# A fused token, attention and int8 block on eight cores: group norm with a wide variance product and a reciprocal root on ACT, all gates ahead of it, and new orders

## The diff under test

- Variance of y: one product with a 128x128 matrix of head blocks of ones, in y's transposed layout and 256 columns wide, in place of two products of 4 columns. ACT takes the reciprocal root of it over 128x256 and DVE multiplies y by it; power, widening and spreading go.
- Weight and bias of the norm are applied by POOL (`affine_y`, two halves), and DVE multiplies by the gate (`gate_y`). Weighing of y and of the gate on ACT goes.
- All eight Silu gates come ahead of one table load, and the roots of the second norm are on ACT as well.
- y and its variance have two banks in turn. Outputs, state updates and q/k transposes share one bank (`bank_t`), where before q/k transposes had their own.
- The weights of q and k are loaded from ACT's queue; the gate's weights come ahead of the rotation tables, which are loaded by tile. Identity and causal mask are made by POOL instead of loaded.
- ACT copies three score banks for POOL to mask, DVE one (two and two before). DVE normalises the first two tiles. The mean of the residual rides as a 257th column. `add_state` keeps all states. POOL multiplies the scales of the second norm; results are written over `h2`; DVE adds the result of tile 7 alone (6 and 7 before).
- 20 products of zeros ahead of the work (25 before), and new orders of steps on all engines.

```diff
-QK_RING = 4
-WARM_UP = 14
+DEEP = 4
+WIDE = D + 4
+WARM_UP = 20
+ACT_BANKS = 3
 
 GROUPS1 = ((0, 1), (1, 2), (2, 4), (4, 6), (6, 8))
-GROUPS2 = ((0, 2), (2, 4), (4, 6), (6, 7), (7, 8))
-TABLES = ((0, 1), (1, 2), (2, 4), (4, 8))
-POOL_END = 6
+NORM_ACT = (2, 3, 4, 5, 6, 7)
+DVE_RESULT = (7,)
+SHIFT_GROUPS = tuple(k for k, (first, end) in enumerate(GROUPS1) if any(first <= t < end for t in NORM_ACT))
 
...
 ORDER = {
     "tensor": """
+        transpose_x 0  project_qk 0  project_qk_rest 0  project_v 0  transpose_x 1  project_qk 1  gate_product 0
+        project_qk_rest 1  project_v 1  gate_product 1  transpose_x 2  transpose_qk 0  project_qk 2  transpose_x 3
+        project_v 2  project_qk_rest 2  transpose_qk 1  gate_product 2  transpose_x 4  project_v 3  project_qk 3
+        project_qk_rest 3  project_v 4  transpose_x 5  gate_product 3  project_qk 4  transpose_x 6  project_v 5
+        project_qk_rest 4  gate_product 4  return_rhs 0  gate_product 5  transpose_x 7  project_qk 5
+        project_qk_rest 5  project_v 6  gate_product 6  transpose_qk 2  project_v 7  gate_product 7  project_qk 6
+        scores 0  update 0  project_qk_rest 6  transpose_qk 3  scores 1  update 1  recall 1  scores 2  update 2
+        retain 0  retain 1  scores 3  variance 0  transpose_qk 4  project_qk 7  transpose_qk 5  variance 1
+        project_qk_rest 7  output 0  scores 4  recall 2  recall 3  update 3  retain 2  update 4  retain 3  update 5
+        variance 2  variance 3  transpose_qk 6  scores 5  output 1  transpose_q 0  recall 4  recall 5  update 6
+        retain 4  ffn 0  output 2  variance 4  scores 6  retain 5  transpose_q 1  transpose_qk 7  variance 5  ffn 1
+        output 3  recall 6  scores 7  retain 6  transpose_q 2  output 4  variance 6  ffn 2  recall 7  retain 7
+        output 5  transpose_q 3  variance 7  transpose_q 4  ffn 3  output 6  transpose_q 5  ffn 4  output 7  ffn 5
+        transpose_q 6  ffn 6  transpose_q 7  ffn 7""",
     "vector": """
+        centre_v 0  stats1 0  aggregate1 0  split_qk 0  normalise1 0  stats1 1  aggregate1 1  split_low 0  split_v 0
+        normalise1 1  rotate 0  stats1 2  split_low 1  stats1 3  aggregate1 2  aggregate1 3  stats1 4  aggregate1 4
+        shift1 2  rotate 1  stats1 5  split_low 2  aggregate1 5  stats1 6  split_low 3  aggregate1 6  shift1 3
+        rotate 2  stats1 7  split_low 4  aggregate1 7  rotate 3  shift1 4  split_low 5  quantise_rhs 0  split_low 6
+        rotate 4  centre_o 0  split_low 7  rotate 5  copy_masked 0  add_state 0  rotate 6  copy_masked 1
+        add_state 1  copy_masked 2  add_state 2  scale_y 0  gate_y 0  copy_masked 3  scale_y 1  residual 0  rotate 7
+        add_state 3  add_state 4  add_state 5  copy_masked 4  row_maximum 0  scale_y 2  gate_y 1  row_scale 0
+        row_inverse 0  copy_masked 5  gate_y 2  scale_y 3  residual 1  row_maximum 1  row_scale 1  add_state 6
+        row_inverse 1  dequantise 0  residual 2  row_maximum 2  row_scale 2  copy_masked 6  gate_y 3  scale_y 4
+        row_inverse 2  gate_y 4  dequantise 1  residual 3  scale_y 5  copy_masked 7  row_maximum 3  row_scale 3
+        row_inverse 3  gate_y 5  residual 4  row_maximum 4  row_scale 4  scale_y 6  row_inverse 4  dequantise 2
+        gate_y 6  residual 5  row_maximum 5  row_scale 5  scale_y 7  row_inverse 5  dequantise 3  gate_y 7
+        residual 6  row_maximum 6  row_scale 6  dequantise 4  row_inverse 6  residual 7  dequantise 5  row_maximum 7
+        row_scale 7  row_inverse 7  dequantise 6  dequantise 7  add_result 7""",
     "scalar": """
+        high_of_qk 0  high_of_v 0  high_of_g 0  split_high 0  split_high 1  copy_v 0  gate 0  normalise1 2
+        split_high 2  normalise1 3  copy_v 1  copy_qk 0  split_high 3  gate 1  copy_v 2  normalise1 4  normalise1 5
+        split_high 4  copy_v 3  gate 2  copy_v 4  split_high 5  normalise1 6  copy_qk 1  gate 3  split_high 6
+        rhs_rows 0  gate 4  normalise1 7  copy_v 5  gate 5  split_high 7  fetch_rhs 0  copy_v 6  gate 6  copy_v 7
+        copy_qk 2  gate 7  load_rsqrt 0  copy_scores 0  copy_qk 3  copy_scores 1  copy_scores 2  square_y 0
+        square_y 1  rstd_y 0  copy_qk 4  copy_scores 3  copy_qk 5  rstd_y 1  copy_scores 4  sum_squares 0
+        square_y 2  square_y 3  rstd2 0  rstd_y 2  copy_qk 6  rstd_y 3  quantise 0  copy_scores 5  copy_q 0
+        sum_squares 1  rstd2 1  quantise 1  square_y 4  rstd_y 4  sum_squares 2  square_y 5  copy_q 1  copy_qk 7
+        copy_scores 6  rstd_y 5  quantise 2  sum_squares 3  copy_scores 7  rstd2 2  square_y 6  copy_q 2  quantise 3
+        rstd_y 6  rstd2 3  sum_squares 4  quantise 4  rstd2 4  square_y 7  copy_q 3  rstd_y 7  copy_q 4  quantise 5
+        sum_squares 5  copy_q 5  rstd2 5  sum_squares 6  rstd2 6  quantise 6  sum_squares 7  copy_q 6  rstd2 7
+        quantise 7  copy_q 7""",
     "gpsimd": """
+        gather 0  gather 1  gather 2  gather 3  gather 4  gather 5  rstd1 0  split_gate 0  rstd1 1  gather 6
+        add_rotated 0  rstd1 2  gather 7  add_rotated 1  rstd1 3  add_rotated 2  rstd1 4  add_rotated 3
+        add_rotated 4  mask_scores 0  mask_scores 1  add_rotated 5  mask_scores 2  double_mean 0  affine_y 0
+        mask_scores 3  affine_y 1  double_mean 1  add_mean 0  double_mean 2  add_rotated 6  affine_y 2
+        add_rotated 7  mask_scores 4  scale2 0  mask_scores 5  add_mean 1  add_result 0  scale2 1  affine_y 3
+        double_mean 3  add_mean 2  affine_y 4  mask_scores 6  add_result 1  affine_y 5  scale2 2  add_mean 3
+        mask_scores 7  double_mean 4  scale2 3  affine_y 6  add_result 2  add_mean 4  affine_y 7  add_result 3
+        scale2 4  scale2 5  add_mean 5  add_result 4  scale2 6  add_result 5  add_mean 6  scale2 7  add_result 6""",
...
-        bank_qkt = psum("bank_qkt", [P, 4, P])
+        bank_t = psum("bank_t", [P, 2 * D])
+        bank_y = psum("bank_y", [P, 2, 2 * D])
         bank_s = psum("bank_s", [P, HPG, 2 * D])
-        bank_y = psum("bank_y", [P, 2 * D])
-        bank_o = psum("bank_o", [P, 2 * D])
+        ps_qkt = bank_t[:, :].rearrange("p (m n) -> p m n", n=P)
+        ps_out = bank_t[:, 0:D + 1]
+        ps_kv = bank_t[:, D + HD:D + HD + HG * HD].rearrange("p (g d) -> p g d", d=HD)
+        rhs_t = bank_t[:, :].rearrange("p (m c n) -> p m c n", m=KC, n=P)
         ps_s = bank_s[:, :, 0:D]
         ps_xt = bank_s[:, 0, D:].rearrange("p (c n) -> p c n", n=P)
         ps_v = bank_s[:, 1, D:]
         ps_g = bank_s[:, 2, D:]
         ps_acc = bank_s[:, 3, D:]
         ps_qt = ps_acc.rearrange("p (c n) -> p c n", n=P)
-        ps_y = bank_y[:, 0:D]
-        ps_rstd = bank_y[:, D:]
-        ps_out = bank_o[:, 0:D + 1]
-        ps_kv = bank_o[:, D + HD:D + HD + HG * HD].rearrange("p (g d) -> p g d", d=HD)
-        ps_var = bank_o[:, D + 4 * HD:D + 4 * HD + HEADS]
-        rhs_t = bank_o[:, :].rearrange("p (m c n) -> p m c n", m=KC, n=P)
+
+        def ps_y(t):
+            return bank_y[:, t % 2, 0:D]
+
+        def ps_var(t):
+            return bank_y[:, t % 2, D:]
 
...
         def _(sp):
+            after = waits_of(sp)
+
+            def load_rot(t):
+                sp.dma_start(rot_sb[:, t, :], rot_t[:, t, :]).then_inc(loaded_rot[t], 16)
+
             sp.dma_start(ids_sb[:, :], ids).then_inc(loaded_ids, 16)
-            sp.dma_start(w_sb[:, :, V_CUT], w_qkv[:, :, V_CUT]).then_inc(loaded_v, 16)
-            for cut in (slice(0, D), slice(D, 2 * D)):
-                sp.dma_start(w_sb[:, :, cut], w_qkv[:, :, cut]).then_inc(loaded_qk, 16)
-            sp.dma_start(ident[:, :], ident_d).then_inc(loaded_ident, 16)
+            sp.dma_start(wv_sb[:, :, :], w_v).then_inc(loaded_v, 16)
+            sp.dma_start(wg_sb[:, :, :], w_g).then_inc(loaded_g, 16)
             sp.wait_ge(gathered[0], 16)
-
-            def load_rot(k):
-                a, b = TABLES[k]
-                sp.dma_start(rot_sb[:, a:b, :], rot_t[:, a:b, :]).then_inc(loaded_rot[k], 16)
-
             load_rot(0)
-            sp.wait_ge(gathered[3], 16)
+            sp.wait_ge(gathered[1], 16)
             load_rot(1)
-            sp.wait_ge(gathered[5], 16)
-            sp.dma_start(wg_sb[:, :, :], w_g).then_inc(loaded_g, 16)
-            for dst, src in ((causal[:, :], causal_d), (cols_sb[:, :], cols)):
-                sp.dma_start(dst, src).then_inc(loaded_late, 16)
+            sp.wait_ge(gathered[4], 16)
+            load_rot(2)
+            sp.dma_start(cols_sb[:, :], cols).then_inc(loaded_cols, 16)
             sp.wait_ge(gathered[7], 16)
-            load_rot(2)
+            load_rot(3)
             sp.dma_start(wo_sb[:, :, 0:D], w_o).then_inc(loaded_o, 16)
             sp.dma_start(rhs_sb[:, :, :], rhs).then_inc(loaded_rhs, 16)
-            sp.wait_ge(rotated, 1)
-            load_rot(3)
+            for t in range(4, TILES):
+                load_rot(t)
 
...
-            def rstd_y(t):
-                after(y_var_done, t + 1)
-                after(rstd_widened, t - RING + 1)
```

(216 more changed lines are left out.)

347 lines of the change are left out of this document (135 added, 212 removed).

## What the kernel has to compute

```python
h = concat(token_table[x], category_table[x])               # (8, 1024, 256)
# attention on X = layernorm(h), 8 heads of 32
Q = xpos(X @ W_Q); K = xpos(X @ W_K, downscale=True); V = X @ W_V
Y = (Q @ K^T * D) @ V                                       # D[s,t] = gamma_h^(s-t), s >= t
mu = Y.mean(-1, keepdims=True); var = Y.var(-1, keepdims=True)   # over each head's 32
Yn = ((Y - mu) / sqrt(var + 1e-5)).reshape(b, s, 256) * gn_weight + gn_bias
h = h + silu(X @ W_G) * Yn @ W_O
# int8 product on L = layernorm(h)
q_lhs = round(L / lhs_scale), q_rhs = round(rhs / rhs_scale)     # scale = absmax / 127
h = h + (q_lhs @ q_rhs) * lhs_scale * rhs_scale
```

## The kernel as it stood

| what | us |
|---|---|
| median of 3 runs (lowest, highest) | 95.95 (95.33, 96.38) |
| span of the profiled execution, slowest core | 93.9 |
| span of the eight cores | 93.0 to 93.9 |
| PE busy | 75.6 (80%) |
| POOL busy | 62.6 (67%) |
| DVE busy | 55.7 (59%) |
| ACT busy | 47.6 (51%) |

### One profiled run, no edit

One profiled execution on the slowest core, in us unless ns is written; L12 is line 12 of the kernel. 1 busy time (PEld: TensorE's weight loads), 2 busy tenths in 40 slices (PEclk: granted clock), 3 DMA queues, 4 the chain that ended last, 5 costly groups with the idle time before them and its releaser, 6 DMA issues.

```text
span 93.9 us, 2293 instructions; the slowest of 8 cores (93.0 to 93.9 us)
## 1 busy us (share of the span) xinstructions
PE 75.6 (80%) x840; PEld 60.1 (64%) x840; DVE 55.7 (59%) x161; ACT 47.6 (51%) x127; POOL 62.6 (67%) x78
## 2 busy tenths in 40 slices
PE   5994895368997999999995999999699739975330
PEld 5984782347895997878792887897466527531100
DVE  0055795906499683566328458765577485787830
ACT  5004622274646646769383394795776614645210
POOL 1777889244743000762999958999999999996500
PEclk9999999999999999999999999999999996699755
DMA  0698775669995000000000000000000011022031
GB/s 2 106 288 193 187 244 116 142 142 230 326 285 241 24 0 0 7 0 0 10 0 0 7 0 0 10 0 0 0 7 0 0 56 56 0 85 69 30 106 56
DMA packets 4075, 7.10 MB, mean 76 GB/s; under 512 B 736, under 2 KB 3040, under 8 KB 3936
## 3 DMA queue, kind: packets, MB, share of 16 engines
q1 hardware_dynamic: 3680, 5.91, 22.5%
q0 software_dynamic: 384, 1.05, 4.9%
HBM read 5.91 MB, written 1.05 MB: 74 GB/s over the span
## 4 chain that ended last, share of the span: by engine, by line
PE 47%; POOL 18%; DMA 11%; issue 8%; DVE 7%; ACT 4%; POOLq 0%; DVEq 0%
PE bank_o L733 6%; POOL h L341 5%; DMA h<-in_table,ids_sb 5%; PE bank_qk L625 5%; PE bank_s L685 5%; DMA wg_sb<-in_w_g 5%; PE bank_qkt L663 4%; PE bank_y L707 3%; PE bank_s L651 3%; POOL y_rstd L375 3%; PE bank_y L696 3%; PE bank_qk L630 3%; POOL h L397 2%; PE bank_s L640 2%; POOL yg L391 2%
## 5 line engine op out<-in xcount | busy, mean ns | idle before, releaser
L375 POOL TENSOR_TENSOR y_rstd<-y_var,half_neg 128x8 f32<-128x8 f32 x8 | 13.4, 1682 | 2.2 <-DVE y_var L512 2.2
L359 POOL TENSOR_SCALAR_AFFINE_SELECT sT<-sT 128x512 f32<-128x512 f32 x8 | 5.1, 635 | 11.4 <-ACT sT L834 11.4
L354 POOL TENSOR_TENSOR qk_rot<-rot_cos,rot_sin 128x512 f32<-128x512 f32 x8 | 10.2, 1278 | 3.2 <-DVE rot_sin L487 3.2
L341 POOL DMA_INDIRECT h<-in_table,ids_sb x8 | 8.4, 1045 | 3.5 <-DMA ids_sb<-in_ids 1.8
L764 PE MATMUL bank_qkt<-zeros 128*128 128x128 f32 x50 | 8.7, 349 | 2.4 <-DMA ident<-in_ident 1.3
L764 PEld LDWEIGHTS bank_qkt<-zeros 128*128 128x128 f32 x50 | 8.3, 260 | 2.6 <-DMA ident<-in_ident 1.5
L733 PE MATMUL bank_o<-wo_sb,zT 128*128 128x257 f32 x32 | 9.3, 417 | 0.4 <-DVE zT L524 0.3
L815 ACT ACTIVATE xhat<-h,shift_sb,rstd_sb 128x256 f32<-128x256 f32 x8 | 4.8, 602 | 8.0 <-DVE shift_sb L472 8.0
L859 ACT COPY rstd_wide<-y_rstd 128x256 f32<-128x256 f32 x8 | 3.2, 406 | 9.4 <-POOL y_rstd L375 9.4
L495 DVE TENSOR_TENSOR sT<-bank_s,causal 128x256 f32<-128x256 f32 x16 | 6.0, 417 | 2.6 <-PE bank_s L685 2.5
L733 PEld LDWEIGHTS bank_o<-wo_sb,zT 128*128 128x128 f32 x32 | 6.0, 210 | 1.6 <-issue 0.9
(11 more groups left out here) (93 smaller groups left out, 203.7 us busy)
## 6 DMA issues: line engine op xcount, KB each, us to landing
rot_sb<-in_rot_t SPq DMA_DIRECT2D x1, 1536.0 KB, 12.4
out<-res SPq DMA_DIRECT2D x8, 128.0 KB, 1.7
w_sb<-in_w_qkv SPq DMA_DIRECT2D x3, 256.0 KB, 4.5
rot_sb<-in_rot_t SPq DMA_DIRECT2D x2, 384.0 KB, 4.9
rot_sb<-in_rot_t SPq DMA_DIRECT2D x1, 768.0 KB, 7.8
wg_sb<-in_w_g SPq DMA_DIRECT2D x1, 256.0 KB, 4.3
wo_sb<-in_w_o SPq DMA_DIRECT2D x1, 256.0 KB, 8.4
rhs_sb<-in_rhs SPq DMA_DIRECT2D x1, 256.0 KB, 8.7
```

What stands on the lines that cost most here:

```text
L341: pool.indirect_dma_start(h0[:, t, :], None, table, bass.IndirectOffsetOnAxis(ap=ids_sb[:, t:t + 1], axis=0))\
L354: nc.gpsimd.tensor_tensor(qk_rot[:, t % QK_RING, :], rot_cos[:, t % RING, :], rot_sin[:, t % RING, :], ALU.add).then_inc(rot_added, 1)
L375: nc.gpsimd.tensor_tensor(y_rstd[:, t % RING, :], y_var[:, t % RING, :], half_neg[:, :], ALU.pow)\
```

## On the chip

Change in run time: -5.7%.

The kernel after takes 90.5 us (median of 4 runs, 90.2 to 92.3) against 95.9 us before: ratio 0.943, 95% interval 0.938 to 0.948. Its profiled execution has a span of 88.7 us, against 93.9 us. Some executions take some per cent longer, with a lower clock on part of the cores; the times of the experiments leave these out, so that the time with a power in front of each affine stands on two executions and the times of the root's place alone and of 34 products of zeros on one each.

The account below looks back on a forecast made before the run. PE's amount of work was taken to bound the middle, POOL with the group-norm chain the last third. Sum: 96.0 - 1.5 (start) - 1 (PE's work) - 2.5 (last third) + 2 (given back) = 93.0 us, range 89.0 to 97.0.

Parts of the forecast that it names:

- a gain at the start: Start: gate weights go ahead of the rotation tables and q/k weights get their own queue; 1.5 us off.
- a small gain in PE's work: PE: spreading transposes go, the wide variance costs 0.9 us more over eight tiles; 1 us off in all.
- a gain in the last third: Last third: POOL loses eight powers, a tile's chain gets shorter, so PE waits less; 2.5 us off.
- a loss by a shared bank: Outputs, state updates and q/k transposes wait for one bank, and scores begin after nearly all projections and gates; plus 2 us.
- well over 2 us: Last third: what a tile's chain loses with power, widening, spreading and variance reading; it gains a root and an affine.
- part of a gain back: Start: what a sixth gather ahead of the first reciprocal root was said to give back; no size of its own.
- A wide sum of squares: PE: one variance product of 256 columns, put at 0.45 us against 0.34 us before.
- an affine pair: A tile's chain: the affine on POOL that it gains, put at about 1.0 us.
- the larger masks: POOL: a mask half wider, put at 2.5 us more work.
- The second table load: ACT: said to fall where ACT has slack, busy 5.2 of 8 us from 40 to 48 us.
- The strongest way to slower: PE loses some 7 us through late attention and the shared bank, giving 98 us; slower by over 1% had chance 0.20.

## Review

### Why the sum came near although three of its terms were wrong

The forecast was 93.0 us, made of a gain at the start, a small gain in PE's work, a gain in the last third and a loss by a shared bank. Measured were 90.5 us, 5.4 us less than before (ratio 0.943, 0.938 to 0.948). The range of 89 to 97 us held it, in part by luck: the gain in the last third was put 4.5 us too small, and against it stood a gain at the start that was in truth a loss. With the start repaired (the first root ahead of the sixth gather, and more products of zeros) the kernel took 87.2 us, which lies outside the range.

**Main cause.** The time fell because POOL no longer raises eight variances a tile to the power -0.5, at 1.68 us each, 13.4 us in all. With that power alone turned into a multiply of 0.21 us (the root is then left out), and nothing else touched, the kernel before took 90.6 us (ratio 0.943, 0.938 to 0.948): the same gain as the whole change. The reverse agrees: an unused power behind each affine of the kernel after, off every chain of its own tile, made it 95.9 us, the time of before. All other parts of the change together bring no net gain, because a worse start cancels a shorter end: against the kernel before without its power, the kernel after ends its last value product 3.6 us later (74.3 against 70.7 us) and takes 3.9 us less from there to its last int8 product (11.2 against 15.0 us).

**The last third was mis-sized.** It was put at 2.5 us, by a tile's chain that loses "well over 2 us". From the end of the last value product to the end of the last int8 product it took 18.2 us before and takes 11.2 us after, 7.0 us less. The step that failed was to price the power as one delay in one tile's chain. POOL was busy 7.8 of 8 us from 72 to 80 us and took its work in a fixed order, so each tile's power also waited behind the work of others: the last tile's sum of squares ended at 76.7 us, its power began at 78.5 us. With the power alone taken out this stretch shrank by 3.1 us, and another 1.8 us came even ahead of the last value product. The other 3.9 of the 7.0 us belong to the rest of the change: the widening, the spreading and POOL's gate product that went, the second norm's roots on ACT, and the new orders. No run takes these apart.

**The start was wrong in sign.** A gain of 1.5 us was forecast from an earlier load of the gate's weights. The load did come earlier, and PE no longer waits for the gate's split (1.1 us before). But the first transposes of x start at 14.25 us instead of 10.76 us. The sixth gather, 1.57 us, stood ahead of the first root on POOL; it was named in the forecast, but only as giving "part of a gain back". Then DVE took 1.35 us for the first normalisation beside POOL's split of the gate weights, where ACT had taken 0.60 us. And the first gather itself began at 3.53 us instead of 2.71 us, which no term had; why is not shown. PE idled 5.7 us and came back at the low clock, 1.2 GHz, with 1.22 us instead of 0.70 us for a first pair of projections. With the root ahead of that gather and 30 products of zeros instead of 20 the kernel took 87.2 us: these two losses cost 3.3 us, and PE, busy 38.6 of 40 us from 24 to 64 us, can't make that up.

**The shared bank gave nothing back that shows.** 2 us were added for it and for attention that begins after nearly all projections. From 24 to 64 us PE is busy 38.6 us after and 38.4 us before. Its matmuls wait 0.4 us in all for the reader of an output product in that bank. With the start repaired the last value product ends at 71.0 us, against 70.7 us in the kernel before without its power, so up to there all other differences together come to 0.3 us. No kernel with separate banks was run, so the bank's own price is not shown.

**Right in mechanism, and nearly in size.** A wide sum of squares takes 0.43 to 0.64 us of the chain (0.45 was estimated, 0.34 before), an affine pair 0.91 us (1.0 estimated), the larger masks 2.0 us more of POOL's time (2.5 estimated). PE's busy time without the zeros fell by 1.9 us, from 66.9 to 65.0 us, where 1 us was expected; the low clock of the start lengthens the second figure. The second table load takes 1.28 us on ACT and PE is busy 7.96 of 8 us from 40 to 48 us around it. The Trainium skill, page "ScalarE: Activation LUTs", section "What ACT_TABLE_LOAD costs", has 1283 ns for it whatever the set; the trace agrees, with 1283 ns for both loads.

**The strongest way to slower** was 98 us, by the shared bank at every tile. It did not occur. The loss came at the start instead.

### What to carry to other kernels

Where an engine is nearly full and works a fixed list, an operation that every tile needs can cost several times its one duration in the last tile's chain: eight powers of 1.7 us were worth 5.3 us in one kernel and 5.4 us behind the affines of the other. Try taking it out alone, as it may give as much as a large rewrite. Where the middle keeps PE full, a loss ahead of its first real products goes to the end (3.3 us here); so look at what stands ahead of the first root before anything is moved there. Keep an engine's list free of steps that wait for another engine's slow answer: here eight powers that DVE's list had to wait for cost 12.6 us, and the same eight that nothing waited for 5.4 us.

### What was not expected of the hardware

DVE's operations on SBUF can take two or three times as long while POOL works. Timeline of the kernel after: the first normalisation on DVE beside POOL's split of the gate weights, and the second, with POOL in a gather.

```profile
12.70 1.25 POOL L347 TENSOR_TENSOR wg_lo<-wg_sb,wg_hi 128x512 fp32r<-128x512 f32 x1
12.75 1.35 DVE L489 TENSOR_SCALAR xhat<-h,mv,rstd_sb 128x256 f32<-128x256 f32 x1 [1.79 <-POOL rstd_sb L355]
...
16.29 0.41 DVE L489 TENSOR_SCALAR xhat<-h,mv,rstd_sb 128x256 f32<-128x256 f32 x1
```

The same form takes 1.35 us and 0.41 us. The gate product on DVE, with two inputs in SBUF, ranges likewise (min/median/max ns):

```profile
L535 DVE TENSOR_TENSOR zT<-ya,gates x8: 415/680/1484, 52.5 to 78.5; 128x256 f32<-128x256 f32 x8
```

Its longest lies beside POOL's addition of a rotated tile, which began first:

```profile
60.64 1.26 POOL L367 TENSOR_TENSOR qk_rot<-rot_cos,rot_sin 128x512 f32<-128x512 f32 x1
60.70 1.48 DVE L535 TENSOR_TENSOR zT<-ya,gates 128x256 f32<-128x256 f32 x1
```

Where the gate product began first, it was POOL's operation that took longer: beside the gate products at 66.78 and 71.78 us, of 0.42 and 0.43 us, POOL's additions over 128x256 took 0.67 and 0.68 us instead of a median of 0.47 us. The Trainium skill, "GPSIMD Engine Reference", section "8. Key points", says that POOL shares its SBUF interfaces with DVE and that they contend for DVE instructions with two SBUF inputs or in a 2-port mode; by that rule the trace agrees for the gate product.

POOL's addition of a column to 128x256 numbers was half as long in the kernel after, where it is written with a second operation, a multiplication by 1.0. Before, then after (min/median/max ns):

```profile
L397 POOL TENSOR_SCALAR h<-h2c,mean x6: 917/934/1100, 61.3 to 83.5; 128x256 f32<-128x256 f32 x6
```

```profile
L389 POOL TENSOR_SCALAR h<-h2c x7: 468/473/675, 55.5 to 82.8; 128x256 f32<-128x256 f32 x7
```

The column also moved into the tile of the input, so the second operation isn't shown to be the cause; an addition of a constant to 1 or 2 numbers, where only the form was changed, went from a median of 238 to 190 ns.
